# Query norm gain as a row on the latent instead of a factor on the weights, with fillers on TensorE and another load order

**Profile.** How to read it: one execution, slowest core, us unless ns; L and a number is a source line. 1 busy time by engine, 2 the same in 40 slices (tenths; PEclk the granted TensorE clock), 3 DMA queues, 4 the chain that set the end, 5 groups by cost and what they waited for, 6 DMA issues and landing times.

```text
span 84.6 us, 1799 instructions; the slowest of 8 cores (83.1 to 84.6 us)
## 1 busy us (share of the span) xinstructions
PE 72.7 (86%) x584; PEld 58.9 (70%) x584; DVE 53.8 (64%) x237; ACT 47.3 (56%) x139; POOL 26.3 (31%) x49
## 2 busy tenths in 40 slices
PE   5467916999996998999999999999999999967940
PEld 5356804567665676986789977979999898855510
DVE  0250274068068697288957995999997994663840
ACT  6010112002642985499969999999974966803010
POOL 2071000005843679658694341400000230004000
PEclk9999999999999999999999999999999999999999
DMA  2969899999983000000000000000000000000011
GB/s 32 271 95 286 281 358 397 309 294 214 407 333 128 0 0 0 8 0 0 4 0 0 0 4 8 0 0 4 0 0 8 0 0 0 0 0 0 0 62 62
DMA packets 2504, 7.54 MB, mean 89 GB/s; under 512 B 256, under 2 KB 832, under 8 KB 2368
## 3 DMA queue, kind: packets, MB, share of 16 engines
q1 hardware_dynamic: 2496, 7.44, 28.3%
HBM read 7.18 MB, written 0.26 MB: 88 GB/s over the span
## 4 chain that ended last, share of the span: by engine, by line
PE 69%; DVE 10%; DMA 6%; issue 6%; ACT 5%; SPq 1%; DVEq 0%; ACTq 0%
PE bank L747 14%; PE bank L873 11%; PE bank L846 10%; DMA fw<-in_ffn_w 6%; PE bank L904 5%; PE bank L827 5%; PE bank L762 4%; PE bank L753 4%; PE bank L786 4%; PE bank L812 3%; PE bank L919 3%; PE bank L771 3%; PE bank L922 2%; DVE oT_lo L683 1%; SPq L276 1%
## 5 line engine op out<-in xcount | busy, mean ns | idle before, releaser
L441 ACT ACTIVATE qb_nope<-qb_nope,low 128x128 f32<-128x128 f32 (+1 forms) x32 | 14.4, 455 | 0.3 <-DVE low L661 0.3
L661 DVE CUSTOM_DVE_ANT_0 qb_nope<-bank,consts 128x128 f32<-128x128 f32 (+1 forms) x32 | 9.7, 353 | 0.4 <-issue 0.4
L347 POOL TENSOR_TENSOR qnat<-qr 128x256 f32<-128x256 f32 x8 | 6.4, 800 | 8.6 <-DVE qr L650 8.6
L676 DVE TENSOR_TENSOR qb_nope<-qb_nope,inv 128x512 f32<-128x512 f32 x12 | 8.5, 712 | 0.1
L450 ACT COPY probT<-bank 128x512 f32<-128x512 f32 x12 | 7.1, 588 | 2.5 <-PE bank L904 1.2
L747 PE MATMUL bank<-consts,qb_nope 128*128 128x128 f32 x48 | 7.4, 276 | 0.0
L812 PEld LDWEIGHTS bank<-wk_raw,qb_nope 128*64 128x64 f32 x128 | 5.3, 170 | 2.1 <-issue 2.1
L343 POOL TENSOR_TENSOR qr<-qnat,consts 128x256 f32<-128x256 f32 x8 | 6.5, 811 | 0.8 <-ACT qnat L424 0.8
L311 POOL TENSOR_SCALAR b_var<-b_mv 128x1 f32<-128x1 f32 x2 | 0.4, 190 | 20.3 <-DVE b_mv L527 20.3
L904 PE MATMUL bank<-probT,kc 128*64 128x128 f32 x96 | 6.3, 277 | 0.0
L424 ACT ACTIVATE qnat<-bank,rms 128x512 f32<-128x512 f32 x8 | 5.5, 688 | 1.5 <-PE bank L846 1.4
(11 more groups left out here) (149 smaller groups left out, 188.9 us busy)
## 6 DMA issues: line engine op xcount, KB each, us to landing
wo_t<-in_wo_t SPq DMA_DIRECT2D x1, 2048.0 KB, 17.3
qb_nope<-in_qb_nope SPq DMA_DIRECT2D x2, 768.0 KB, 9.8
rotary_raw<-in_rotary SPq DMA_DIRECT2D x2, 512.0 KB, 9.7
wk_raw<-in_wk SPq DMA_DIRECT2D x1, 512.0 KB, 7.8
wv_raw<-in_wv SPq DMA_DIRECT2D x1, 512.0 KB, 12.3
fw<-in_ffn_w SPq DMA_DIRECT2D x1, 352.0 KB, 5.4
qkv_wt<-in_qkv_w SPq DMA_DIRECT2D x1, 320.0 KB, 9.8
x_sb<-in_x SPq DMA_DIRECT2D x1, 256.0 KB, 2.9
```

The costliest lines, as they stand in the source:

```text
L347: nc.gpsimd.tensor_tensor(qnat[:, n % QBUF, :, KL:KD], qr1[:, n % 2], qr2[:, n % 2], ALU.add).then_inc(rot_ready, 1)
L441: last = nc.scalar.activation(prob[:, n % BUF, part], neg[:, n % BUF, part], ACT.Exp, scale=-1.0, bias=low[:, t, h:h + 1], accum_out=den[: ...
L661: last = nc.vector.tensor_tensor_reduce(neg[:, n % BUF, part], score_ps[n % 2][:, part], mask[:, S - width:S], 1.0, BIG, ALU.add, ALU.min, ...
L676: nc.vector.tensor_tensor(by_head, by_head, inv[:, t, heads].unsqueeze(2).broadcast_to([P, GROUP[t], width]), ALU.mult).then_inc(prob_read ...
```

**Timings so far.**

| | us |
|---|---|
| median of 3 runs | 86.83 |
| lowest, highest | 86.47, 86.98 |
| the profiled execution | 87.06 |
| its span on the slowest core | 84.6 |
| TensorE busy in it | 72.7 (86%) |
| VectorE busy | 53.8 (64%) |
| ScalarE busy | 47.3 (56%) |
| GpSimd busy | 26.3 (31%) |

**Reference program.**

```python
x = x + 0.5 * ffn(layernorm(x))        # router, top 8 of 64, lora, base product
x = x + attention(layernorm(x))
x = x + 0.5 * ffn(layernorm(x))

# attention: 16 heads, query latent 192, key latent 64, rotary part 64
q_a = h @ w_qa.T
q = rmsnorm(q_a, g_qa) @ w_qb.T        # g_qa: one gain for each of the 192 latent columns
ckv = h @ w_kva.T                      # 64 latent columns and 64 rotary key columns
kv = rmsnorm(compressed_kv, g_kva) @ w_kvb.T
q_pe, k_pe = rotary(q_pe), rotary(k_pe)
scores = query @ key.T * 192 ** -0.5   # causal, softmax, values, w_o
```

**Modification.** The gain is no longer multiplied into the weights. VectorE makes a diagonal matrix from it, TensorE multiplies a matrix of ones by it, so that every partition holds the gain as a row, and ScalarE copies the row out of PSUM. The copy of the query latent out of PSUM becomes a product with this row. The squares, the rotary key parts and the key latent are read from PSUM and are no longer copied. The four passes of VectorE that scaled the rotary weights are gone. TensorE gets 26 filler products of 128 x 128 in the place of the five warm ones, both routing products run ahead of the base products, and base_f.1 comes ahead of base_f.0. The stage orders of all engines are otherwise rearranged too, and the loads come in another order.

```diff
-        warm.0.4 turn_x_f.0.0 warm.0.1 turn_x_f.1.0 route_f.0.0 base_f.0.0 route_f.1.0 turn_h_f.0.0 turn_h_f.1.0
-        base_f.1.0 lora_f.0.0 lora_f.1.0 absorb.0.0 absorb.1.0 turn_x_q.0.0 absorb.0.1 qkv.0.0 absorb.1.1
-        latents.0.0 absorb.0.2 absorb.1.2 turn_x_q.1.0 chunk.0.0 absorb.0.3 absorb.1.3 chunk.0.1 qkv.1.0
...
+        fill.0.0 fill.0.1 fill.0.2 fill.0.3 fill.0.4 fill.0.5 fill.0.6 fill.0.7 fill.0.8 fill.0.9 fill.0.10
+        turn_x_f.0.0 fill.0.11 turn_x_f.1.0 fill.0.12 fill.0.13 route_f.0.0 route_f.1.0 fill.0.14 base_f.1.0
+        fill.0.15 fill.0.16 fill.0.17 fill.0.18 fill.0.19 base_f.0.0 turn_h_f.0.0 gains.0.0 lora_f.0.0
+        turn_h_f.1.0 absorb.0.0 absorb.1.0 lora_f.1.0 fill.0.20 fill.0.21 turn_x_q.0.0 absorb.0.1 absorb.1.1
+        qkv.0.0 fill.0.22 fill.0.23 turn_x_q.1.0 fill.0.24 latents.0.0 fill.0.25 absorb.0.2 absorb.1.2 chunk.0.0
...
+            load(consts[:, 0:C_MASK], consts_in[:, 0:C_MASK], ident_loaded)
             load(x_sb[:], x, x_loaded)
-            load(consts[:, 0:C_MASK], consts_in[:, 0:C_MASK], ident_loaded)
             load(fw[:], ffn_w, ffn_w_loaded)
+            load(wk_raw[:], wk, wk_loaded)
             load(gains[:], gains_in, gains_loaded)
-            load(wk_raw[:], wk, wk_loaded)
-            heads = [slice(half * HALF_HEADS, (half + 1) * HALF_HEADS) for half in range(2)]
+            load(lora_t[:], lora_b, lora_loaded)
             load(qb_nope[:, heads[0]], qb_nope_in[:, heads[0]], qb_nope_loaded[0])
-            load(lora_t[:], lora_b, lora_loaded)
             load(qkv_wt[:], qkv_w, qkv_w_loaded)
-            load(consts[:, C_MASK:C_ALL], consts_in[:, C_MASK:C_ALL], tables_loaded)
             load(rotary_raw[:, :, heads[0]], rotary_in[:, :, heads[0]], rotary_loaded[0])
             load(qb_nope[:, heads[1]], qb_nope_in[:, heads[1]], qb_nope_loaded[1])
             load(rotary_raw[:, :, heads[1]], rotary_in[:, :, heads[1]], rotary_loaded[1])
+            load(consts[:, C_MASK:C_ALL], consts_in[:, C_MASK:C_ALL], tables_loaded)
...
+                dve.wait_ge(ident_loaded, 16)
+                nc.vector.tensor_scalar(gdiag[:, 0:P], ident, gains[:, G_Q:G_Q + 1], -SCORE_SCALE, ALU.mult, ALU.mult)
+                nc.vector.tensor_scalar(gdiag[:, P:2 * P].rearrange("p (n c) -> p n c", n=2),
+                                        ident[:, 0:QT].unsqueeze(1).broadcast_to([P, 2, QT]), gains[:, G_Q + 1:G_ALL], -SCORE_SCALE, ALU.mult, ALU.mult)\
+                    .then_inc(gdiag_ready, 1)
...
+                pe.wait_ge(gdiag_ready, 1)
+                mm(score_ps[0][:, 0:2 * P], warm_src[:], gdiag[:], start=True, stop=True).then_inc(gqs_psum, 1)
...
+                act.wait_ge(gqs_psum, 1)
+                nc.scalar.copy(gqs[:], score_ps[0][:, 0:2 * P]).then_inc(gqs_ready, 1)
...
-                nc.vector.tensor_copy(raw[:, t, 0:QL], bank[:, 0:QL])
-
-                nc.vector.tensor_copy(raw[:, t, QL:2 * P + KD], bank[:, P:QKV]).then_inc(raw_ready, 1)
+                dve.wait_ge(gqs_ready, 1)
+                nc.vector.tensor_tensor(raw[:, t, 0:P], bank[:, 0:P], gqs[:, 0:P], ALU.mult)
+                nc.vector.tensor_tensor(raw[:, t, P:2 * P].rearrange("p (n c) -> p n c", n=2),
+                                        bank[:, P:QL].unsqueeze(1).broadcast_to([P, 2, QT]),
+                                        gqs[:, P:2 * P].rearrange("p (n c) -> p n c", n=2), ALU.mult).then_inc(raw_ready, 1)
...
-            def rotary_scale(i):
-                half, part = divmod(i, 2)
-                heads = slice(half * HALF_HEADS, (half + 1) * HALF_HEADS)
-                dve.wait_ge(rotary_loaded[half], 16)
-                dve.wait_ge(gqs_ready, 1)
-                nc.vector.tensor_scalar(rotary_raw[:, part, heads, :], rotary_raw[:, part, heads, :], gqs[:, part:part + 1], None,
-                                        ALU.mult).then_inc(rotary_scaled, 1)
...
-            def warm(n):
-
-                for _ in range(n):
-                    mm(probT_ps[:, 0:P], warm_src[:], warm_src[:], start=True, stop=True)
+            def fill():
+
+                mm(score_ps[1][:, 0:P], warm_src[:], warm_src[:], start=True, stop=True)
```

More of the change, by code:

```diff
@@ L62 @@
     "tensor": """
-        warm.0.4 turn_x_f.0.0 warm.0.1 turn_x_f.1.0 route_f.0.0 base_f.0.0 route_f.1.0 turn_h_f.0.0 turn_h_f.1.0
-        base_f.1.0 lora_f.0.0 lora_f.1.0 absorb.0.0 absorb.1.0 turn_x_q.0.0 absorb.0.1 qkv.0.0 absorb.1.1
-        latents.0.0 absorb.0.2 absorb.1.2 turn_x_q.1.0 chunk.0.0 absorb.0.3 absorb.1.3 chunk.0.1 qkv.1.0
-        keys.0.0 turn_q.0.0 chunk.0.2 latents.1.0 scores.0.0 turn_q.0.1 chunk.0.3 scores.0.1 turn_q.0.2
-        chunk.1.0 wvo.0.0 chunk.1.1 scores.0.2 turn_q.0.3 keys.1.0 chunk.1.2 turn_p.0.0 turn_q.1.0 scores.0.3
@@ L68 @@
[L68 to L72, removed]
@@ new lines @@
+        qkv.0.0 fill.0.22 fill.0.23 turn_x_q.1.0 fill.0.24 latents.0.0 fill.0.25 absorb.0.2 absorb.1.2 chunk.0.0
+        absorb.0.3 absorb.1.3 chunk.0.1 qkv.1.0 chunk.0.2 latents.1.0 keys.0.0 turn_q.0.0 chunk.0.3 scores.0.0
+        turn_q.0.1 wvo.0.0 turn_q.0.2 scores.0.1 chunk.1.0 scores.0.2 turn_q.0.3 chunk.1.1 turn_p.0.0 keys.1.0
+        scores.0.3 turn_q.1.0 chunk.1.2 wvo.0.1 scores.1.0 turn_q.1.1 chunk.1.3 turn_p.0.1 scores.1.1 values.0.0
+        wvo.0.2 values.0.1 turn_p.0.2 turn_q.1.2 scores.1.2 scores.1.3 turn_p.0.3 values.0.2 wvo.0.3 values.0.3
@@ L74 @@
+        turn_p.1.0 scores.1.4 scores.1.5 turn_p.1.1 project.0.0 turn_p.1.2 turn_q.1.3 project.0.1 turn_p.1.3
+        scores.1.6 values.1.0 values.1.1 values.1.2 turn_p.1.4 scores.1.7 turn_x_b.0.0 turn_p.1.5 values.1.3
+        values.1.4 values.1.5 turn_p.1.6 project.1.0 turn_p.1.7 route_b.0.0 values.1.6 values.1.7 project.1.1
+        project.1.2 project.1.3 turn_x_b.1.0 route_b.1.0 turn_h_b.0.0 base_b.1.0 base_b.0.0 turn_h_b.1.0
+        lora_b.0.0 lora_b.1.0
     """,
     "scalar": """
-        turn_x_f.0.0 gate_f.0.0 turn_x_f.1.0 gate_f.1.0 turn_h_f.0.0 turn_h_f.1.0 turn_x_q.0.0 rotary_w.0.0
@@ L77 @@
[L77 to L81, removed]
@@ L82 @@
-        exps.1.3 turn_p.1.1 exps.1.4 turn_p.1.2 exps.1.5 turn_p.1.3 exps.1.6 o.1.0 turn_p.1.4 turn_p.1.5
-        exps.1.7 turn_x_b.0.0 turn_p.1.6 gate_b.0.0 turn_p.1.7 o.1.1 o.1.2 o.1.3 turn_x_b.1.0 turn_h_b.0.0
-        gate_b.1.0 turn_h_b.1.0
+        turn_x_f.0.0 turn_x_f.1.0 gate_f.0.0 gate_f.1.0 turn_h_f.0.0 turn_h_f.1.0 gains.0.0 absorb.0.0
+        turn_x_q.0.0 rotary_w.0.0 rotary_w.0.1 absorb.0.1 latents.0.0 turn_x_q.1.0 squares.0.0 rotary_w.0.2
+        rotary_w.0.3 chunk.0.0 absorb.0.2 absorb.0.3 chunk.0.1 chunk.0.2 latents.1.0 turn_q.0.0 keys.0.0
@@ new lines @@
+        chunk.0.3 turn_q.0.1 squares.1.0 wvo.0.0 turn_q.0.2 exps.0.0 chunk.1.0 exps.0.1 turn_q.0.3 chunk.1.1
+        keys.1.0 turn_q.1.0 exps.0.2 chunk.1.2 turn_p.0.0 turn_q.1.1 exps.0.3 turn_p.0.1 wvo.0.1 exps.1.0
+        wvo.0.2 o.0.0 turn_p.0.2 turn_q.1.2 exps.1.1 turn_p.0.3 exps.1.2 wvo.0.3 chunk.1.3 turn_p.1.0 exps.1.3
+        turn_p.1.1 o.0.1 exps.1.4 turn_q.1.3 turn_p.1.2 exps.1.5 turn_p.1.3 turn_p.1.4 exps.1.6 turn_p.1.5 o.1.0
+        exps.1.7 turn_p.1.6 turn_x_b.0.0 o.1.1 turn_p.1.7 o.1.2 gate_b.0.0 o.1.3 turn_x_b.1.0 gate_b.1.0
@@ L85 @@
+        turn_h_b.0.0 turn_h_b.1.0
     """,
     "vector": """
[L87 to L100, removed]
+        norm_f.0.0 norm_f.0.1 shift_f.0.0 norm_f.1.0 norm_f.1.1 shift_f.1.0 gate_f.0.0 gate_f.1.0 gate_f.0.1
@@ new lines @@
+        gate_f.0.2 gate_f.1.1 gate_f.0.3 gate_f.0.4 gate_f.1.2 gate_f.0.5 gate_f.1.3 gate_f.0.6 gate_f.1.4
+        gains.0.0 gate_f.1.5 gate_f.1.6 add_f.0.0 norm_q.0.0 norm_q.0.1 shift_q.0.0 add_f.1.0 norm_q.1.0
+        norm_q.1.1 shift_q.1.0 raw.0.0 absorb.0.0 absorb.0.1 latents.0.0 key_rotary.0.0 absorb.0.2 absorb.0.3
+        rotate.0.0 raw.1.0 keys.0.0 rotate.0.1 keys_low.0.0 latents.1.0 rotate.0.2 scores.0.0 rotate.0.3
+        key_rotary.1.0 scores.0.1 keys.1.0 invert.0.0 scale_p.0.0 rotate.1.0 keys_low.1.0 invert.0.1 scores.0.2
@@ new lines @@
+        rotate.1.1 turn_q.1.0 scores.0.3 scale_p.0.1 wvo.0.0 invert.0.2 rotate.1.2 scale_p.0.2 scores.1.0
+        turn_q.1.1 invert.0.3 wvo.0.1 scores.1.1 wvo.0.2 scale_p.0.3 invert.1.0 o.0.0 scores.1.2 scale_p.1.0
+        invert.1.1 turn_q.1.2 scores.1.3 invert.1.2 scale_p.1.1 wvo.0.3 rotate.1.3 scale_p.1.2 scores.1.4
+        invert.1.3 o.0.1 scale_p.1.3 invert.1.4 scores.1.5 turn_q.1.3 scale_p.1.4 invert.1.5 scores.1.6
+        add_p.0.0 norm_b.0.0 scale_p.1.5 shift_b.0.0 scores.1.7 invert.1.6 scale_p.1.6 norm_b.0.1 o.1.0
@@ L101 @@
+        invert.1.7 scale_p.1.7 o.1.1 gate_b.0.0 o.1.2 o.1.3 gate_b.0.1 add_p.1.0 shift_b.1.0 norm_b.1.0
+        gate_b.0.2 norm_b.1.1 gate_b.0.3 gate_b.0.4 gate_b.0.5 gate_b.0.6 gate_b.1.0 gate_b.1.1 gate_b.1.2
+        gate_b.1.3 gate_b.1.4 gate_b.1.5 gate_b.1.6 add_b.0.0 add_b.1.0
     """,
     "gpsimd": """
-        norm_f.0.0 norm_f.1.0 norm_q.0.0 rotary_w.0.0 rotary_w.0.1 rms.0.0 rotary_w.0.2 rotate.0.0 rotary_w.0.3
```

(83 more changed lines are left out.)

1 line of the change is left out of this document (removed).

**Effect.** Faster: a run takes 5.8% less time than it did.

| | before | after |
|---|---|---|
| median of 4 runs, us | 86.65 | 81.58 |
| lowest, highest | 86.40, 86.98 | 81.45, 81.88 |
| ratio after to before, 95% interval | | 0.9417 (0.9372 to 0.9463) |
| profiled execution | 87.06 | 81.54 |
| its span on the slowest core | 84.6 (core 7) | 79.7 (core 1) |

A forecast was written before the change was run, and what follows sets the result against it. TensorE, always busy from 30 us, bounds the kernel, so the first query chunk sets the end. Terms of 4.3, 2 less up to 1, and perhaps 0.5 us, with qb_nope keeping some, sum to 6.0: 86.8 to 80.8 us, range 78.8 to 83.6.

The forecast's parts named there:

- TensorE is at half rate ahead of the chunk and the fillers end that: TensorE before the first query chunk: works at 1.2 instead of 2.4 GHz; fillers from the start bring the fast level at about 7 us.
- the products from 14 us on save 4.3 us: Chain from 14.08 us: base product, lora products, absorb stages and qkv save about 1.0, 1.0, 1.3 and 1.0 us, 4.3 in sum.
- routing both tiles first is worth 2 us, less up to 1 because the gains land later: Ahead of the gate: full-rate routing before base products saves 2 us, less up to 1 as gains and biases land behind wk.
- the first half of qb_nope lands near 13 us and keeps some of the gain: Load issued at 3.03 us, 9.8 us on its way by the median: lands near 13 us and keeps some of the gain.
- four scale passes gone, 0.5 us: VectorE: four scale passes go, perhaps 0.5 us on the path; multiplying on the way out of PSUM costs no more than copies.
- the middle keeps its work, so the start's gain reaches the end: From 30 us TensorE is busy all the time with unchanged work, so the end moves by what moves the first query chunk.
- slower with 88 us because the fast level isn't reached early or is lost in the gate: First step's start: slow fillers sit in TensorE's queue ahead of routing, new order adds waits, 88 us; chance of slower 0.04.

**Why the forecast held, and where its steps missed.**

The forecast was 80.8 us, a gain of 6.0 us, within 78.8 to 83.6; the kernel took 81.58 us, a gain of 5.07.

**The main cause.** On the slowest core TensorE runs at its fast level before 5.5 us instead of from about 23 us, and keeps that level through the first step's gate, the chain of VectorE (exp, reciprocal, top 8) for which TensorE used to wait 2.56 us. Ahead of the first chunk (the product that makes the queries of four heads), the product that makes a tile's latents (qkv) fell from 2.23 to 1.34 us, two absorb stages from 1.97 to 1.15 and a base product from 1.93 to 1.03; the chunk starts at 21.04 us instead of 27.07. What shows this as the cause: fillers alone (products whose result nobody uses), put into the kernel before, brought it from 86.4 us down to between 82.2 and 83.6, and its first chunks, in the mean of the cores, from 25.9 to 22.5 us. Everything of the change but the fillers and TensorE's new order in the first step left them at 25.3 us, with a time of 87.82 us, slower than before (ratio 1.0165, 1.0099 to 1.023), in part by slow products at the end. A share of the 6 us is order and not clock: one base product now runs inside the gate's wait and no longer behind it.

**The step "TensorE is at half rate ahead of the chunk and the fillers end that".** The first half held. The granted clock of core 5 of the kernel before reads 0.50 from 14 to 21 us, 1.2 of 2.4 GHz, with TensorE busy all the time, and the rows are twice as long. The page "TensorE: Matmul & The Clock Gate" of the Trainium skill, in "Part 1: The HAM clock gate", says that the slow rate is the default and that activity releases it; the traces here agree. The second half was too narrow. The fillers are one way to unbroken work. The other is that both routing products now run first, so that both base products stand in the gate's wait. With only five dummy products in the kernel they fill it (2.82 us for eight rows, partly at half rate), and the fast level was there by 12 us. TensorE's new order alone took the first chunks from 25.3 to 20.8 us and the kernel from 87.82 to 83.19 us. The other 21 fillers brought no earlier chunk (21.0 us); the medians are 1.6 us apart, the ratios about 1.2, with intervals that overlap at the edge, and where that lies is open. The two ways overlap, so their gains don't add up: fillers alone gave 2.8 to 4.2 us, the change without the 21 fillers about 3.2, the whole 5.07.

**The step "the products from 14 us on save 4.3 us".** About right: 3.9. The forecast had 1.0, 1.0, 1.3 and 1.0 us for a base product, the lora products, the absorb stages and qkv; the rows give 0.9, 0.7, 1.5 and 0.9. From the end of the gate to the first chunk the slowest core went from 13.26 us (13.81 to 27.07) to 8.36 (12.68 to 21.04): 4.9 us, which is to be set against the forecast's 4.3 and 0.5 for the scale passes. That the base product left this stretch altogether took another 1.0 us out of it, which the forecast's 4.3 doesn't hold, and the new product that spreads the gain put 0.7 in.

**The step "routing both tiles first is worth 2 us, less up to 1 because the gains land later".** The sum fits (1.13 us by the end of the gate), the reason doesn't. The gains cost nothing: the gate's first use of them at 9.84 us follows the reciprocal with no wait for a load. What took the time was x, now second in the queue behind 64 KB: it was first used between 3.42 and 3.74 us on the eight cores before and between 3.75 and 5.45 after, on the slowest core of each kernel at 3.64 and 5.15, and routing started there at 7.97 instead of 7.07 us. The forecast had not looked at x.

**The step "the first half of qb_nope lands near 13 us and keeps some of the gain".** It cost nothing. The first absorb stage started at 13.71 us on the slowest core right behind the product ahead of it, and on none of the eight cores did TensorE wait for this load. At the first chunk the forecast's 6.0 us came out as 6.03, by terms of which some were too large and some too small.

**The step "four scale passes gone, 0.5 us".** Too small, by a size that is only roughly known. With the gain back on the weights, and the passes well placed, the kernel took 82.59 us, about 1 us more; with the last pass behind the key's rotary parts it took 84.94. The passes cost little as work (0.49 us each). They cost because VectorE waits in them for the rotary weights' load: with fillers alone it stood there 1.9 to 3.35 us on four cores, on the worst of them with qkv done 2.2 us before the latent's copy came, and with the well placed passes it stood 1.5 to 1.7 us on three cores. Once TensorE is fast, the loads set the pace, and a VectorE stage that waits for one holds all behind it.

**The step "the middle keeps its work, so the start's gain reaches the end".** Held for the middle: first chunk to the last transposes of the third step 49.31 us before, 49.40 after.

**What the forecast lacked.** The end. On cores 1, 3 and 7 the last base products ran partly at half rate (3.03 to 3.43 us for eight rows, 1.93 on the others), and the stretch from the last transposes to the end grew from 8.2 to 9.3 us. That is the gap between 6.03 us gained at the first chunk and 4.9 in the span. The new order puts routing ahead of the gate's transpose there and leaves TensorE idle 1.01 and 0.55 us, with 1.01 and 0.24 before. Over all profiled executions, such slow products stand on 19 of 40 cores of the kernels with the new order at the end, on none of 16 with the old one, and on none of 8 with six fillers in the gaps. So the order of the end goes with the lost clock; that it is the longer gap which tips it is argued, since no run put back this order alone. The six fillers gave 80.71 us in one execution, but their median of 81.75 us can't be told from 81.58.

**The rival, slower with 88 us because the fast level isn't reached early or is lost in the gate.** It didn't come: the fast level was reached in the fillers (22 rows in 4.42 us) and not lost in the gate. But the change without its fillers and TensorE's new order did land there, at 87.82 us.

**What to carry to other kernels.**

Compare the duration of one and the same product early and late in the trace before trusting the clock column: 2.23 us against 1.24 told of a gain of several microseconds where the column said 1.00. Then look for the wait that breaks TensorE's work (here the gate) and fill it first with real products whose results are needed later: here they brought the first chunk as early without the extra dummy products as with them. When TensorE gets faster, check each stage of the other engines that waits for a load and stands ahead of the critical one: it was free before and isn't now.

**What the runs showed of the hardware.**

The time at which the clock rises, counted from the start of a core's own span, differs between cores that run the same program. In one execution of the changed kernel the same 22 filler rows, all starting at 1.05 us, took 4.30 us on core 7, 4.42 on core 1, 4.65 on core 4 and 5.06 on cores 0 and 3. The page "TensorE: Matmul & The Clock Gate" of the Trainium skill, in the same part, says that the window in which activity is watched runs freely and isn't reset by the start of a kernel; the spread here agrees with that. In the kernel before, the rise fell into the critical stretch, and its first chunks started anywhere from 25.45 to 27.07 us; after the change they start within 20.61 and 21.34 us. An early fast level doesn't ensure this: with fillers alone the first chunks spread from 21.57 to 24.02 us, as a load came late on some cores.

A short wait can be enough to lose the level: on core 5 of the kernel before, TensorE was idle for 2.56 us after rows at full rate, and the granted clock fell to 0.50 between 11.5 and 12 us.

The place of a load in the queue shows: x alone at the head was first used at 3.42 to 3.74 us on the eight cores, and behind 64 KB at 3.75 to 5.45 us.

The trace's clock column can read 1.00 beside rows at half rate: on core 7 of the kernel before it did so from 14 to 21 us, while on core 5 it read 0.50. From 7 to 10 us it read 1.00 on cores 2 to 4 too, beside a base product of 1.97 us.
